# Loads of 2 MB for one chain, both rows one behind, and the left-over block weighed inside the next slab, in a decayed graph sum with LayerNorm

## The edit

A load now brings a group of four blocks, which is two pairs, for one chain: 2 MB, each partition one run of 16 KB, where before it was two runs of 4 KB; the ring has four such buffers. All four blocks are shifted by one partition, so the low block too has a row 0 that belongs to another group; a DMA on the chip copies it from the mask two pairs on. `wts` has four buffers for each chain, the comparing may run further ahead, and a slab's left-over block is counted after the first pair of the next slab, its sums copied, added and transposed in that slab's steps 0 to 4.

```diff
-    UNITS = 8
-    MASKS = {HI: 8, LO: 6}
-    AHEAD = [3, 2, 1, 1]
+    UNITS = 4
+    MASKS = 7
+    AHEAD = [5, 5, 4, 3]
+    WTS = 4
+    ADD_X, TURN = 2, (3, 4)
-    NORM_FIRST, NORM_LAST = (2, 6), (4, 8)
+    NORM_FIRST, NORM_LAST = (6, 8), (8, 10)
...
-        adj_ring = [sb(f"adj_ring{r}", [P, CHAINS, ROWS], fp32) for r in range(UNITS)]
+        adj_ring = [sb(f"adj_ring{r}", [P, BLOCKS, ROWS], fp32) for r in range(UNITS)]
+        mask = [sb(f"mask{i}", [P, 2, CHAINS, ROWS], bf16) for i in range(MASKS)]
...
+        evictions = []
         for i in range(STEPS):
-            units += [(LO, i), (HI, i + TWO)]
+            evictions += [(LO, i), (HI, i)]
+            if i > 0 and i % PAIRS == 0:
+                evictions.append((OVER, i // PAIRS - 1))
+        evictions.append((OVER, SLABS - 1))
...
+        ALL = STEPS // TWO
+        group_order = list(range(ALL - 1)) + [ALL, ALL - 1]
+        units = [(g, c) for g in group_order for c in CS]
+        pairs = [TWO * g + k for g in group_order for k in range(TWO)]
...
-                return min(len(units), 2 * (i + AHEAD[min(i // PAIRS, SLABS - 1)]) + 4)
+            return min(len(pairs), max(i + AHEAD[min(i // PAIRS, SLABS - 1)],
+                                       place[i] + 1, place[i + TWO] + 1))
...
                 if u >= UNITS:
-                    was, before = units[u - UNITS]
-                    sp.wait_ge(mask_ready[was], before + 1)
+                    g_before, c_before = units[u - UNITS]
+                    sp.wait_ge(mask_ready[c_before], place[TWO * g_before + TWO - 1] + 1)
...
+                    first = (c * ALL + g) * P - 1
+                    sp.dma_start(tile[rows, :, :], of_neighbours[first:first + rows.stop, :, :])\
...
+            def copy_row(i):
+                k, source = i % MASKS, (i + TWO) % MASKS
+                for c in CS:
+                    pool.wait_ge(mask_ready[c], max(place[i], place[i + TWO]) + 1)
...
+                pool.dma_start(mask[k][0:1, LO, :, :], mask[source][0:1, LO, :, :])\
+                    .then_inc(row_copied[k], 16)
...
                 save_row(i)
+                if i + TWO < STEPS:
+                    copy_row(i + TWO)
...
+                dve.tensor_scalar(mask[j][rows, :, c, :], adj_ring[u % UNITS][rows, k % TWO * 2:k % TWO * 2 + 2, :],
+                                  0.0, None, ALU.not_equal).then_inc(mask_ready[c], 1)
...
                 if b == LO:
-                    pe.wait_ge(mask_ready[LO], i + 1)
+                    pe.wait_ge(mask_ready[c], place[i] + 1)
+                    pe.wait_ge(row_copied[i % MASKS], (i // MASKS + 1) * 16)
...
+            def added_after(e):
+                b, i = evictions[e]
+                if b == OVER:
+                    return [] if i < SLABS - 1 else [e - 1]
+                if i < PAIRS:
+                    return [e - 1] if e > 0 else []
+                slab, n = divmod(i, PAIRS)
+                if (b, n) == (HI, 0):
+                    return []
+                if (b, n) == (HI, 1):
+                    return [number[LO, i - 1], number[HI, i - 1], number[LO, i]]
+                return [e - 1]
```

More of the change, by code:

```diff
@@ L56, in bass_decayed_graph_layernorm @@
     LEFT = 2 * PAIRS
-    EVACS = 2 * PAIRS + 1
-    CARRIES = PAIRS + 1
     ADDED, TURNED, STATS, MOMENTS, VAR, CENTRED, SCALED = range(1, 8)
@@ L71, in sem @@
             return ctx.enter_context(nc.semaphore(name))
-        adj_ring = [sb(f"adj_ring{r}", [P, CHAINS, ROWS], fp32) for r in range(UNITS)]
-        mask = {b: [sb(f"mask_{name}{i}", [P, CHAINS, ROWS], bf16) for i in range(MASKS[b])]
-                for b, name in ((HI, "hi"), (LO, "lo"))}
+        adj_ring = [sb(f"adj_ring{r}", [P, BLOCKS, ROWS], fp32) for r in range(UNITS)]
+        mask = [sb(f"mask{i}", [P, 2, CHAINS, ROWS], bf16) for i in range(MASKS)]
         left_adj = sb("left_adj", [LEFT, CHAINS, ROWS], fp32)
         left = [sb(f"left{i}", [P, CHAINS, ROWS], bf16) for i in range(X_BUFFERS)]
-        wts = [[sb(f"wts{c}_{i}", [P, ROWS], bf16) for i in range(2)] for c in CS]
+        wts = [[sb(f"wts{c}_{i}", [P, ROWS], bf16) for i in range(WTS)] for c in CS]
         x_cols = sb("x_cols", [P, HALF], fp32)
@@ L143, in bass_decayed_graph_layernorm @@
         left_loaded = sem("left_loaded")
-        mask_ready = {HI: sem("hi_ready"), LO: sem("lo_ready")}
+        mask_ready = [sem(f"mask_ready{c}") for c in CS]
+        row_copied = [sem(f"row_copied{i}") for i in range(MASKS)]
         left_ready = sem("left_ready")
         carried = [sem(f"carried{c}") for c in CS]
-        row_saved = [sem(f"row_saved{i}") for i in range(MASKS[HI])]
+        row_saved = [sem(f"row_saved{i}") for i in range(MASKS)]
         counted = [sem(f"counted{c}") for c in CS]
@@ L151, in bass_decayed_graph_layernorm @@
         sums_copied = [sem(f"sums_copied{c}") for c in CS]
+        freed = [sem(f"freed{c}") for c in CS]
         turns_made = [sem(f"turns_made{c}") for c in CS]
@@ L156, in bass_decayed_graph_layernorm, with turning, chains_of, rows_of @@
         stored_last = [sem(f"stored_last{c}") for c in CS]
-        units = [(HI, 0), (HI, 1)]
+        evictions = []
         for i in range(STEPS):
-            units += [(LO, i), (HI, i + TWO)]
+            evictions += [(LO, i), (HI, i)]
+            if i > 0 and i % PAIRS == 0:
+                evictions.append((OVER, i // PAIRS - 1))
+        evictions.append((OVER, SLABS - 1))
+        number = {what: e for e, what in enumerate(evictions)}
+        def turning(e):
+            b, i = evictions[e]
+            return i % PAIRS if b == LO and i >= PAIRS and i % PAIRS in TURN else None
+        def chains_of(e):
+            return [c for c in CS if TURN[c] != turning(e)] + [c for c in CS if TURN[c] == turning(e)]
+        carries = []
+        for i in range(STEPS):
+            carries.append(i)
+            if i > 0 and i % PAIRS == 0:
+                carries.append((OVER, i // PAIRS - 1))
+        carries.append((OVER, SLABS - 1))
+        carry_number = {what: k for k, what in enumerate(carries)}
+        ALL = STEPS // TWO
+        group_order = list(range(ALL - 1)) + [ALL, ALL - 1]
+        units = [(g, c) for g in group_order for c in CS]
+        pairs = [TWO * g + k for g in group_order for k in range(TWO)]
+        place = {i: k for k, i in enumerate(pairs)}
+        FIRST = (0, 0)
         def compared_by(i):
-            return min(len(units), 2 * (i + AHEAD[min(i // PAIRS, SLABS - 1)]) + 4)
+            return min(len(pairs), max(i + AHEAD[min(i // PAIRS, SLABS - 1)],
+                                       place[i] + 1, place[i + TWO] + 1))
         def loads_by(u):
-            pieces = sum(3 if units[k] in FIRST else 1 for k in range(u % UNITS, u + 1, UNITS))
+            pieces = sum(3 if units[k] == FIRST else 1 for k in range(u % UNITS, u + 1, UNITS))
             return pieces * 16
-        FIRST = [(HI, 0), (HI, 1)]
-        def rows_of(b, i):
+        def rows_of(i):
             return slice(0, 1 if i >= STEPS else P)
@@ L191, in load @@
             def load(u):
-                b, i = units[u]
-                slab, n = divmod(i, PAIRS)
-                group, block = divmod(2 * n + (b == LO), BLOCKS)
+                g, c = units[u]
                 if u >= UNITS:
-                    was, before = units[u - UNITS]
-                    sp.wait_ge(mask_ready[was], before + 1)
+                    g_before, c_before = units[u - UNITS]
+                    sp.wait_ge(mask_ready[c_before], place[TWO * g_before + TWO - 1] + 1)
                 tile, loaded = adj_ring[u % UNITS], adj_loaded[u % UNITS]
[L199 to L204, removed]
-                else:
-                    rows = rows_of(b, i)
-                    first -= b == HI
-                    sp.dma_start(tile[rows, :, :], by_chain[first:first + rows.stop, block, :, :])\
+                if (g, c) == FIRST:
+                    part = 16
+                    sp.dma_start(tile[part:P, :, :], of_neighbours[part - 1:P - 1, :, :]).then_inc(loaded, 16)
+                    sp.dma_start(tile[1:part, :, :], of_neighbours[0:part - 1, :, :]).then_inc(loaded, 16)
+                    sp.dma_start(tile[0:1, :, :], of_neighbours[P - 1:P, :, :]).then_inc(loaded, 16)
+                else:
+                    rows = rows_of(TWO * g)
+                    first = (c * ALL + g) * P - 1
+                    sp.dma_start(tile[rows, :, :], of_neighbours[first:first + rows.stop, :, :])\
                       .then_inc(loaded, 16)
@@ L228, in _ @@
                 load(u)
-                if u % (2 * PAIRS) == 2 * X_LOAD:
-                    load_left(u // (2 * PAIRS))
+                if u % PAIRS == X_LOAD:
+                    load_left(u // PAIRS)
             for c in CS:
@@ L251, in _ @@
             pool.wait_ge(const_steps, 7)
-            for t, behind in ((count_hi, 1), (count_lo, 0)):
+            for t in (count_hi, count_lo):
```

(162 more changed lines are left out.)

18 lines of the change are left out of this document (8 added, 10 removed).

## What the kernel has to compute

```python
support = input @ weight                       # 8192 x 64
mask = (adj != 0).astype(support.dtype)        # 8192 x 8192
rank = jnp.cumsum(mask, axis=1)
deg = rank[:, -1:]
k = jnp.minimum(deg, 100.0)
pos = rank - (deg - k)
w = mask * jnp.where(pos > 0, 0.5 ** (k - pos), 0.0)
out = w @ support + bias
x = _layernorm(x + out, axis=-1)               # eps 1e-5
```

## Baseline

| | before |
|---|---|
| time, median of 3 (lowest, highest) | 770.22 us (762.42, 774.38) |
| the profiled execution's time, its span | 771.86 us, 770.0 us |
| TensorE matmul busy | 621.0 us (81%) |
| VectorE busy | 525.3 us (68%) |
| ScalarE busy | 520.7 us (68%) |
| GpSimd busy | 179.4 us (23%) |
| load queue | 272.17 MB in 71,050 packets, 94.5% of 16 engines' span |
| chain that ended last | DMA 54%, SyncE's queue 17%, TensorE 13%, VectorE 10% |

### Its profile

One profiled execution on the slowest core, in us unless ns is written; L12 is line 12 of the kernel. 1 busy time (PEld: TensorE's weight loads), 2 busy tenths in 40 slices (PEclk: granted clock), 3 DMA queues, 4 the chain that ended last, 5 costly groups with the idle time before them and its releaser, 6 DMA issues.

```text
span 770.0 us, 8646 instructions
## 1 busy us (share of the span) xinstructions
PE 621.0 (81%) x2791; PEld 251.1 (33%) x2791; DVE 525.3 (68%) x717; ACT 520.7 (68%) x539; POOL 179.4 (23%) x175
## 2 busy tenths in 40 slices
PE   2547798888877996888887988888886996888893
PEld 2412233333323442332333433333333432333331
DVE  0766666676738986666757977766665986767656
ACT  0226676777766885676776877777674885777783
POOL 4011121132112541111212531213111541112021
PEclk9999999999999999999999999999998999999998
DMA  9999999999998999999999999999999999999900
GB/s 214 371 328 387 377 395 375 401 406 402 405 335 267 397 380 352 404 389 387 409 407 286 394 378 402 406 396 409 407 407 312 345 362 380 395 410 406 392 26 29
DMA packets 75749, 275.88 MB, mean 358 GB/s; under 512 B 8886, under 2 KB 8886, under 8 KB 75578
## 3 DMA queue, kind: packets, MB, share of 16 engines
q1 hardware_dynamic: 71050, 272.17, 94.5%
q0 software_dynamic: 4576, 2.11, 1.0%
q10 hardware_dynamic: 80, 1.05, 0.6%
HBM read 272.68 MB, written 2.10 MB: 357 GB/s over the span
## 4 chain that ended last, share of the span: by engine, by line
DMA 54%; SPq 17%; PE 13%; DVE 10%; issue 3%; ACT 2%; POOLq 0%; DVEq 0%; POOL 0%; ACTq 0%
DMA adj_ring<-in_adj_blocks 51%; SPq L208 16%; PE count L570 5%; PE acc L596 4%; DVE mask_hi L375 3%; DMA left<-mask_hi 2%; PE count L565 2%; ACT wts L346 2%; DVE mask_lo L375 2%; DVE mask_hi L397 2%; DVE sums L450 1%; PE count L604 1%; DVE support L437 1%; ACT sums L360 1%; PE count L582 1%
## 5 line engine op out<-in xcount | busy, mean ns | idle before, releaser
L346 ACT ACTIVATE wts<-count 128x1024 uint16<-128x1024 f32 x520 | 504.9, 1025 | 204.8 <-PE count L570 193.6
L596 PE MATMUL acc<-wts,support 128*128 128x512 bf16 x1024 | 307.6, 382 | 0.0
L316 POOL DMA_DIRECT2D left<-mask_hi x128 | 129.8, 1014 | 540.8 <-DVE mask_hi L397 456.4
L375 DVE TENSOR_SCALAR mask_hi<-adj_ring 128x2048 bf16<-128x2048 f32 (+1 forms) x130 | 159.7, 1229 | 112.0 <-DMA adj_ring<-in_adj_blocks 72.9
L570 PE MATMUL count<-mask_hi,count_all 128*128 128x512 bf16 x512 | 153.0, 380 | 98.7 <-DVE mask_hi L397 83.7
L375 DVE TENSOR_SCALAR mask_lo<-adj_ring 128x2048 bf16<-128x2048 f32 x128 | 156.4, 1222 | 81.1 <-DMA adj_ring<-in_adj_blocks 72.3
L397 DVE TENSOR_TENSOR mask_hi<-wts,mask_hi 1x1024 bf16<-1x1024 uint16 x248 | 166.7, 673 | 5.9 <-ACT wts L346 5.9
L565 PE MATMUL count<-mask_lo,count_lo 128*128 128x512 bf16 x512 | 154.5, 384 | 4.1 <-DVE support L437 4.0
L570 PE MATMUL count<-mask_hi,count_hi 128*128 128x512 bf16 x512 | 154.0, 383 | 0.8 <-ACT wts L346 0.8
L596 PEld LDWEIGHTS acc<-wts,support 128*128 128x128 f16 x1024 | 100.6, 98 | 123.7 <-issue 4.4
L570 PEld LDWEIGHTS count<-mask_hi,count_all 128*128 128x128 bf16 x512 | 42.1, 97 | 186.5 <-issue 138.0
(11 more groups left out here) (68 smaller groups left out, 101.3 us busy)
## 6 DMA issues: line engine op xcount, KB each, us to landing
adj_ring<-in_adj_blocks SPq DMA_DIRECT2D x254, 1024.0 KB, 19.3
left_adj<-in_adj_blocks SPq DMA_DIRECT2D x16, 128.0 KB, 12.5
left<-mask_hi POOLq DMA_DIRECT2D x128, 4.0 KB, 5.8
adj_ring<-in_adj_blocks SPq DMA_DIRECT2D x2, 896.0 KB
out<-result POOLq DMA_DIRECT2D x6, 256.0 KB, 7.8
x_cols<-in_x_columns ACTq DMA_DIRECT2D x1, 1024.0 KB, 7.5
x_cols<-in_x_columns SPq DMA_DIRECT2D x1, 1024.0 KB, 11.3
out<-result SPq DMA_DIRECT2D x2, 256.0 KB, 2.0
```

What stands on the lines that cost most here:

```text
L316: pool.dma_start(left[slab % X_BUFFERS][LEFT + n:LEFT + n + 1, :, :], mask[HI][i % MASKS[HI]][0:1, :, :]).then_inc(row_saved[i % MASKS[HI] ...
L346: act.activation(wts[c][e % 2][:, :].bitcast(u16), count[c][:, :], ACT.Relu, scale=float(OWN)).then_inc(wts_ready[c], 1)
L375: dve.tensor_scalar(mask[b][k][rows, :, :], adj_ring[u % UNITS][rows, :, :], 0.0, None, ALU.not_equal).then_inc(mask_ready[b], 1)
L596: now = mm(sums_of[h], sup.rearrange("p s d -> p (s d)"), wts[c][e % 2][:, h * BANK:(h + 1) * BANK], start=k == 0, stop=k == EVACS - 1, sk ...
```

## Forecast, written ahead of the run

The prediction took the loads to bound the kernel. From 770 us it took 18 for slab ends and 25 for load rate, added 5 for the tail, giving 732, stated as 730 us, range 700 to 764.

## Timing with the edit

Change in run time: +2.9%.

The changed kernel takes 792.02 us (median of four, 788.09 to 795.38) where the kernel before took 768.34 us beside it: a ratio of 1.0291, 95% interval 1.0237 to 1.0345. It is slower. The profiled execution has a span of 790.8 us against 770.0. Every ratio here is to the kernel before in the same round; its median was 768.34 us beside the changed kernel and 775.87 and 775.95 us beside the later runs, so times of different rounds compare to about 1% only.

The account below looks back on a forecast made before the run.

Parts of the forecast that it names:

- The step that failed: Row copy before the low block's count: 5.8 us to land, hidden in most slabs by comparing ahead; no time added.
- the sum: Whole kernel: 770 - 18 - 25 + 5 = 732 us, stated as 730 us.
- the way to the slower side: Row copy, count, eviction and carry loop over two steps: about 11.5 us, against 5.2 us a step for loads; about 790 us.
- the whole slower side: Whole kernel: slower by over 2%, chance 0.14.
- The rate term: Loads in slow stretches such as 250 to 415 us: 16 KB runs lift 383 to 401 GB/s or slightly more; 25 us gained.
- The slab-end term: Slab ends, where the load rate falls: weighing the left-over block inside the next slab removes the loss, some 18 us.
- The tail: After the last load: coarser pieces leave about two more steps, adding 5 us to a 35 us tail after some overlap.
- The rival: Last slab: four 2 MB buffers, each held until two pairs are compared, starve loads; 775 to 792 us, no chance given.

## Looking back

### Why the prediction was wrong

The prediction was 730 us, faster, and the kernel came out slower at 792.02 us, a ratio of 1.0291 (1.0237 to 1.0345).

**The main cause is the new on-chip row copy.** It is a DMA that GpSimd issues and that takes 6.3 us in the median to land; TensorE's count of the low block waits for it, and in the last slab the comparing runs three pairs ahead (`AHEAD` is 5, 5, 4, 3 for the four slabs), too few to hide it: compare, copy, count, weights and carry form a loop of 12.6 us for two steps, where the loads of two steps need 9.9 us. With the copies left out the kernel took 743.86 us (0.963 of the kernel before, 0.9541 to 0.9718). In the profiles that is 47.2 us: 7.1 before the last slab begins, 29.6 in it up to the last compare (157.7 us in place of 187.3), 10.5 behind that compare. With the same copies made by VectorE in 0.68 us each the kernel took 754.07 us (0.9752, 0.9675 to 0.983). So the wait for the DMA, not the copying, turns a gain of 2.5% into a loss of 2.9%; in the last slab GpSimd stood idle before the copy and issued it within half a us of the compare's end, so the wait is the landing and not GpSimd's other work. With only three pairs ahead in every slab the time was 906.9 us (one execution), and a slab took 208 to 210 us in place of 167.

**The step that failed** is the sentence that the comparing runs ahead far enough to hide the copy in most slabs. For slabs 0 to 2, with five, five and four ahead, it holds roughly (167, 167 and 173 us a slab; without the copies the three together take 7 us less). But the sum then put nothing for the one slab that the words "in most" leave out, the last, with three ahead. The loop was named as the way to the slower side, over two steps, at 5.8 us a step. It was priced over all 128 steps, and the whole slower side had a chance of 0.14; it runs at 6.3 us a step, and only over the last 32. That its 790 us lie near the measured time is chance: 128 steps of 5.8 us are 742 us, what the other 48 us are is not said, and the 21 us won earlier and a longer end are not in it. The diff said where the loop would act, for the comparing-ahead of each slab stands in it.

**The rate term** (25 us, by lifting slow stretches to 401 GB/s or a little over) had the right sign and was sized too low in rate: away from the slab ends the loads now run at 421 to 425 GB/s. The one stretch that it was read from, 165 us at 383 GB/s, is worth 7.4 us at 401, so most of the 25 us stood on no row. With the loads in runs of 4 KB again and everything else as in the changed kernel the rate there was 410, so the run length itself gives about 14 GB/s. After 559 us, where the last slab begins, the changed kernel was 8.4 MB ahead, 21 us at the old rate; none of it reached the end, because there the loads no longer set the time. Even with the copies left out the gain was 3.7%, where the sum had 38 us, 4.9%.

**The slab-end term** (18 us, the rate's loss at the slab ends) is not seen in the loads. At the first slab's end the rate falls from 424 to 356 GB/s for 35 us and to 376 for the next 50: 5.6 + 5.7 = 11.3 us of loads. In the same two stretches the kernel before ran at 291 and 379 GB/s against 401: 9.6 + 2.7 = 12.3 us. The work of the slab's end was moved into the next slab, but the dip stayed; it is there without the row copies too (349 and 395 GB/s), and its cause stays open.

**The tail** was put at 5 us more, for steps left behind the last load. From the last compare of a full block to the end it is 44.5 us against 31.0, so 13.5 us. With VectorE copying or without the copies it is 33.8 and 34.0: some 3 us are then the coarser pieces and whatever else changed, and 10 us the row copies by DMA, which stand in front of the last four steps. Comparing five pairs ahead does not touch this part: that kernel took 766.28 us (0.9921, 0.9869 to 0.9973), with an end of 44.1 us, though its last slab up to the last compare was down to 159.6 us.

The rival, that the ring of four 2 MB buffers alone starves the loads, falls with the 743.86 us: the ring was the same there.

### What to carry to other kernels

A transfer on the chip that stands between two engines in a loop over steps is priced by its landing, and by how many steps share one round of the loop: price it in the stretch with the least work done ahead, not in the typical one. A small copy from one row to another in the same partition can be cheaper on an engine: here 0.68 us on VectorE in place of 6 us. Not on any engine with time to spare, though: on GpSimd it took 2.7 us, slowed VectorE, and the kernel took 810.95 us. A higher load rate is worth something only where the loads still end last.

### What the runs showed of the hardware

The 4 KB copies within the chip (row copies and saved rows) took 3.9 to 14.1 us to land, 6.3 in the median, between 40 and 559 us of the changed kernel, where the DMA engines were nearly full. Once no loads were left they took 1.5 to 2.8 us (from 743.37 us on; with five pairs ahead 1.5 to 2.4 us, from 719.18 us on). That points to the loads' packets as what lengthens it, though VectorE has less to do by then too, and no run separates the two. For a DMA that GpSimd issues, the Trainium skill, page "DMA: Bandwidth & Descriptors", section "Anatomy of one DMA — SWDGE (gpsimd) path", gives 2.0 us plus the bytes at 436 GB/s. The copies at the empty queue come near to that; under load the measured 6.3 us in the median decides.

GpSimd's own copy of 2,048 bf16 elements in one partition took 2.7 us in the mean and slowed VectorE: its carry of 1,024 elements went from 675 to 967 ns. The Trainium skill, page "SBUF — State Buffer", section "SBUF: two separate sides", says that VectorE and GpSimd share a pair of ports under an exclusive lock, which a VectorE operation with two inputs in SBUF takes against a GpSimd operation that reads SBUF. The carry has two such inputs, so this would explain its slowing; that the lock is what was met here was not shown.

TensorE's granted clock was lower where TensorE waited more: in the changed kernel 0.98 up to 559 us, with matmuls busy 82% of the time, and 0.93 from 559 to 700 us, with 78%. With five pairs ahead everywhere it was 0.96 over the whole span, with three pairs 0.91, and matmul busy time rose from 623.0 to 672.4 us for the same 2,791 matmuls.
